# Leaf products of a fast-feedforward stage padded with zeros to the whole TensorE array

### Which function is being tuned?

```
def _fff(x, node_w, node_b, w1, b1, w2, b2):
    for _ in range(DEPTH):                      # DEPTH = 4
        pw = node_w[cur]
        score = jnp.einsum('nd,nd->n', xf, pw) + node_b[cur]
        cur = 2 * cur + 1 + (score >= 0).astype(jnp.int32)
    leaf = cur - N_NODES
    sel = jax.nn.one_hot(leaf, N_LEAVES, dtype=xf.dtype)
    hidden_all = jax.nn.relu(jnp.einsum('nd,ldh->lnh', xf, w1) + b1[:, None, :])   # h = 64
    hidden = hidden_all * sel.T[:, :, None]
    out = jnp.einsum('lnh,lho->no', hidden, w2) + sel @ b2
```

### Which lines change?

The tile of the hidden product's weights gets 128 instead of 64 columns, and the columns 64 to 127 are zeros. The product writes all 128 partitions of PSUM; the relu still reads the first 64. The output product contracts over all 128 rows instead of 65; rows 65 to 127 of both of its operands are zeros. The zeros are written once by VectorE before the first block. ScalarE's three operations of a block are as large as before.

```diff
-        wb1 = [cut(KD * LEAFW).rearrange("p (k n) -> p k n", k=KD) for _ in range(3)]
+        wb1 = [cut(KD * P).rearrange("p (k n) -> p k n", k=KD) for _ in range(3)]
...
                     for k in range(KD):
-                        mm = pe.matmul(ps[0:LEAFW, 2 + b % 2, 0:P], wb1[b % 3][:, k, :], xb_t[b % 2][:, k, :],
+                        mm = pe.matmul(ps[:, 2 + b % 2, 0:P], wb1[b % 3][:, k, :], xb_t[b % 2][:, k, :],
                                        start=(k == 0), stop=(k == KD - 1))
...
-                    pe.matmul(ps[:, 4 + b % 2, 0:D], hb[b % 2][0:LEAFW + 1, :], wb2[b % 3][0:LEAFW + 1, 0:D],
+                    pe.matmul(ps[:, 4 + b % 2, 0:D], hb[b % 2][:, :], wb2[b % 3][:, 0:D],
                               start=True, stop=True).then_inc(f["om"], 1)
...
-                    act.activation(wb1[b % 3][:, :, :].unsqueeze(2), leaf_w1[tab][:, :, bass.ds(leaf, 1), :], ACT.Copy)\
+                    act.activation(wb1[b % 3][:, :, 0:LEAFW].unsqueeze(2), leaf_w1[tab][:, :, bass.ds(leaf, 1), :], ACT.Copy)\
...
-                dve.memset(hb[0][LEAFW:LEAFW + 1, :], 1.0)
-                dve.memset(hb[1][LEAFW:LEAFW + 1, :], 1.0).then_inc(f["one"], 1)
+                for i in range(2):
+                    vlink(dve, dve.memset(hb[i][LEAFW:P, :], 0.0))
+                    dve.memset(hb[i][LEAFW:LEAFW + 1, :], 1.0)
+                for i in range(3):
+                    dve.memset(wb1[i][:, :, LEAFW:P], 0.0)
+                    ins = dve.memset(wb2[i][LEAFW:P, :], 0.0)
+                ins.then_inc(f["one"], 1)
```

### What did one profiled run look like?

The page is one execution under the profiler, slowest core; times in us unless marked ns, Lnnn a source line. Parts: engine busy times, 40 slices in busy tenths (PEclk is TensorE's granted clock), DMA queues, the critical chain, the costliest instruction groups (busy, mean ns, idle before and its releaser), DMA issues.

```text
span 2051.0 us, 23513 instructions
## 1 busy us (share of the span) xinstructions
PE 1642.9 (80%) x8319; PEld 883.4 (43%) x8319; DVE 1182.4 (58%) x2194; ACT 886.4 (43%) x1309; POOL 279.1 (14%) x346
## 2 busy tenths in 40 slices
PE   1799999997378659747999999986874888996887
PEld 1243333334134558623433333353354555664555
DVE  7498989975755400167898999755473222221222
ACT  1327777774235112112177777743621333342221
POOL 2001111100010020152000100100202602203000
PEclk7899999999679679968799999997885555556999
DMA  4823446100271335129022231009507544332000
GB/s 144 201 56 73 114 114 131 16 2 1 57 149 18 111 117 181 56 65 215 24 33 32 33 44 21 2 10 222 95 1 237 178 120 143 116 106 72 11 11 21
DMA packets 126981, 171.91 MB, mean 84 GB/s; under 512 B 22904, under 2 KB 92524, under 8 KB 126737
## 3 DMA queue, kind: packets, MB, share of 16 engines
q1 hardware_dynamic: 111440, 138.60, 29.0%
q0 software_dynamic: 15424, 31.80, 4.9%
HBM read 100.73 MB, written 69.29 MB: 83 GB/s over the span
## 4 chain that ended last, share of the span: by engine, by line
PE 55%; DVE 23%; issue 8%; DMA 7%; ACT 4%; POOL 2%; SPq 2%; POOLq 0%; ACTq 0%; DVEq 0%
PE ps L627 12%; DVE arena L1153 12%; PE ps L574 9%; PE ps L803 5%; PE ps L795 4%; PE ps L649 4%; PE ps L865 3%; PE ps L844 3%; PE ps L760 3%; PE ps L749 3%; PE ps L586 2%; ACT arena L974 2%; PE ps L785 2%; DMA arena<-leaf_in 1%; PE ps L494 1%
## 5 line engine op out<-in xcount | busy, mean ns | idle before, releaser
L1153 DVE TENSOR_REDUCE arena<-ps 128x2 f32<-128x1024 f32 (+2 forms) x800 | 675.1, 886 | 118.1 <-PE ps L574 65.0
L974 ACT ACTIVATE arena<-ps 128x1024 f32<-128x1024 f32 (+1 forms) x576 | 559.1, 1023 | 280.5 <-PE ps L649 278.2
L574 PE MATMUL ps<-k_stack,q_stack 48*128 48x512 f32 x1024 | 313.1, 486 | 69.4 <-DVE arena L1153 41.6
L627 PE MATMUL ps<-arena 128*32 128x512 f32 x2304 | 315.4, 620 | 4.0 <-ACT norm L966 2.5
L574 PEld LDWEIGHTS ps<-k_stack,q_stack 48*128 48x128 f32 x1024 | 127.2, 188 | 366.8 <-DVE arena L1153 313.4
L649 PE MATMUL ps<-q_stack,k_stack 50*128 50x512 f32 x1024 | 253.4, 434 | 4.7 <-DVE arena L1240 2.2
L1575 POOL DMA_DIRECT2D q_stack<-arena x128 | 66.0, 522 | 726.8 <-DVEq L1182 703.4
L649 PEld LDWEIGHTS ps<-q_stack,k_stack 50*128 50x128 f32 x1024 | 127.9, 189 | 50.3 <-ACT arena L974 32.0
L1461 DVE COPY arena<-ps 128x256 f32<-128x256 f32 x93 | 39.6, 426 | 163.7 <-PE ps L803 163.7
L494 PE MATMUL ps<-ident,norm 128*128 128x128 f32 x192 | 43.1, 388 | 109.4 <-DVE norm L1093 108.7
L803 PE MATMUL ps<-arena 65*128 65x256 f32 x186 | 113.4, 715 | 0.0
(11 more groups left out here) (223 smaller groups left out, 2064.4 us busy)
## 6 DMA issues: line engine op xcount, KB each, us to landing
arena<-in_moe_w SPq DMA_DIRECT2D x16, 1024.0 KB, 7.8
q_stack<-q_parts SPq DMA_DIRECT2D x192, 64.0 KB, 5.5
k_stack<-k_parts SPq DMA_DIRECT2D x96, 128.0 KB, 6.2
leaf_in<-arena POOLq DMA_DIRECT2D x3, 4096.0 KB, 17.0
arena<-q_parts SPq DMA_DIRECT2D x96, 128.0 KB, 5.0
arena<-leaf_in SPq DMA_DIRECT2D x45, 256.0 KB, 3.0
leaf_out<-arena SPq DMA_DIRECT2D x45, 256.0 KB, 2.2
q_parts<-arena SPq DMA_DIRECT2D x16, 512.0 KB, 8.7
```

Source lines behind the costliest of these rows:

```text
L574: mm = pe.matmul(ps[:, bank + c - first, :], queries(a, gi, j, False, qc * CH + qt * P, P), keys(a, gi, j, False, kc * CH, CH), start=True ...
L627: mm = pe.matmul(ps[32 * j:32 * j + 32, 4, :], va[:, t, h * VW:h * VW + 32], probs[n % 2][:, j, :], start=(kt == 0), stop=(kt == a.ktiles ...
L974: act.activation(probs[n % 2][0:a.krows, 2 * pr:2 * pr + 2, :], ps[0:a.krows, 2 * pr:2 * pr + 2, :], ACT.Exp, scale=scale)\
L1153: dve.tensor_reduce(dst, src, AX.X, ALU.max).then_inc(s["mfree"], 1)
```

### What were the times without the change?

| what | value |
|---|---|
| median of three runs | 2023.69 us |
| profiled execution, its own time | 2052.76 us |
| its span | 2051.0 us |
| TensorE busy / VectorE / ScalarE / GpSimd | 80% / 58% / 43% / 14% |
| mean granted clock of TensorE over the span | 0.837 |
| granted clock, 1600 to 1850 us (leaf blocks) | 0.50 |
| granted clock, 1900 to 1950 us (last attention) | 1.00 |
| L795, hidden product, 128 rows * 64 columns, x372 | 103.8 us busy |
| L803, output product, 65 rows * 128 columns, x186 | 113.4 us busy |
| L785, transposes, 128*128, x186 | 59.2 us busy |

### Faster or slower?

New time over old: 0.9709, so faster.

The changed kernel takes 1970.68 us (median of ten runs, 1961.51 to 1986.34). The kernel before, run beside it, takes 2036.42 us (2018.12 to 2058.64). The ratio is 0.9709, with a 95% interval from 0.966 to 0.9757. The ratio is taken over the executions in the faster of two states alone, where it comes to about 59 us; the medians lie 66 us apart. The profiled execution took 1965.89 us; its span is 1964.1 us.

What follows compares the result with a forecast made beforehand. The prediction took TensorE at clock 0.50 as the leaf stage's limit, then ScalarE after the change. Gain 93 x (2.63 - 1.65) = 91 us, less about 13; 2023.7 - 78 gives 1945 us, range 1918 to 1995.

Steps and rivals of the forecast that it cites:

- TensorE was the limit, at its low clock: Leaf stage: TensorE busy all 50.00 us at clock 0.50; its chain alone takes 2.63 us a block, 245 us for 93.
- The clock rises because the array is filled: Leaf stage: both products use half the array; filling it, 2.20 of 2.63 us, lifts the clock to 1.00 soon after the start.
- Half the time per block, 1.3 to 1.45 us, with weight loads exposed: Leaf block: at clock 1.00 TensorE would need about half of 2.63 us, exposed weight loads included.
- 0.20 us more if the clock had stayed: Counter-case, hidden product: clock stays 0.50, wider weight loads add 93 x 0.20 = 19 us, 2043 us; chance of within 2%: 0.19.
- ScalarE ends the block at 1.65 us: Leaf block: ScalarE's 0.67, 0.61 and 0.36 us give 1.64, say 1.65, without waiting for TensorE; gain 91 us.
- The 0.67 us from the output product to ScalarE's first copy: Leaf block: time from output product's end to first weight copy, claimed to be mostly the load of the leaf's number.
- About 13 us off for late loads and clock dips: Leaf stage: estimated deduction from the 91 us gain for late input transfers, cold start and clock falling back during ScalarE waits.

### Why was the prediction right in direction and range, and where it missed?

The main cause: with a hidden product of 64 columns and an output product of 65 rows TensorE ran the stage of 93 leaf blocks at a granted clock of 0.50 (1.2 GHz), although the profile shows it busy without a pause. With both filled to 128 the clock is 0.98 from 1600 to 1650 us, unchanged transposes go from 422 to 273 ns, and the stage from 265.4 to 180.7 us. With the wider tiles and memsets alone the kernel took as long as before (ratio 1.0007), so the shapes of the products do it. In the profile of that run the clock rose late in the stage, which took 240.8 us, so the gain in the stage is 60 us against one execution with the old shapes and 85 against the other.

**TensorE was the limit, at its low clock: right.** It was busy for all 50.00 us from 1700 to 1750 us, and the chain of waits of a block held nothing else.

**The clock rises because the array is filled: right in effect, too simple in its reason.** Filling both products was not needed. With the hidden product alone at 128 columns the ratio was 0.9703, with the output product alone at 128 rows 0.9767 and at 96 rows 0.9774. With 65 columns and 65 rows, where hardly more of the array is used, the one run took 1977.94 us, against 2017.76 at the lowest for the kernel before. That run also ended stalls between the products. So it stays possible that the use of the array over time decides, stalls included; stalls alone do not, as the clock rose with them in place (96 and 128 rows). What exactly is counted stays open.

The Trainium skill, page "TensorE: Matmul & The Clock Gate", Part 1, section "What's actually happening", says that the gate is set by how busy the engine has been recently. The traces do not agree if busy is read as the profile's busy time. The first row below is of the kernel before, where the clock stays at 0.50 in this execution; the second is of the run with 96 rows, just as busy, and there the clock of the next 20 us was 0.92.

```profile
1720.00:1740.00 20.00, 20.00 (x62) 12.75 (x61) 5.96 (x14) 7.55 (x24) 0.00 (x0) 0.50 0.35 106
```

```profile
1680.00:1700.00 20.00, 20.00 (x61) 12.73 (x62) 6.51 (x16) 7.08 (x22) 0.75 (x1) 0.50 0.39 115
```

The profile's busy time holds the stalls as well, so it does not say how much the array itself worked.

**Half the time per block, 1.3 to 1.45 us, with weight loads exposed, and 0.20 us more if the clock had stayed: wrong in size, and in sign for the second.** The excess in the old block was not the weight loads. At the same clock of 0.50 a block fell from 2.63 to 2.13 us, so even with the clock unchanged 93 x 0.50 = 46 us would have been saved (an estimate from these two). In the old block the weight loads of the 64-column product and of the output product behind it each stood behind 0.33 us of idle, as these rows of the kernel before show:

```profile
1642.98 0.50 PEld L803 LDWEIGHTS ps<-arena 65*128 65x128 f32 x2 [0.33 <-issue]
...
1644.56 0.71 PEld L795 LDWEIGHTS ps<-arena 128*64 128x64 f32 x4 [0.33 <-issue]
```

At the full clock it is 0.17 us, and with 65 columns or more the output product's load follows without it. So at the full clock TensorE needs 1.12 us, not 1.3. The Trainium skill, page "TensorEngine Tiling (Array Packing)", section "Key Properties", says that a change of the tiling mode drains the engine. The trace agrees as far as these 0.33 and 0.17 us on either side of the 64-column product go; that they are a change of mode is not shown.

How the 85 us divide can only be bounded, as the clock can't be held. With 64 columns and 128 rows, the stalls kept and the clock mostly up, the stage took 195.1 us, 70 us less than the 265.4. The stalls alone are worth the 46 us of the estimate above. Each taken alone, the clock is thus the larger part; the two overlap, since a stall is shorter at the full clock.

**ScalarE ends the block at 1.65 us: wrong in size, and in the changed kernel it was the loaded rows that most often ended the wait.** The 0.67 us from the output product to ScalarE's first copy held more than the read of the leaf's number. Where ScalarE had no one to wait for, only 0.37 to 0.39 us lay before that copy, and its copies followed at 1674.45, 1675.70 and 1676.96 us, 1.26 us a block, in these rows of the changed kernel's timeline:

```profile
1674.45 0.31 ACT L1015 ACTIVATE arena<-arena 128x128 f32 x1 [0.70 <-PE ps L803]
...
1675.70 0.31 ACT L1015 ACTIVATE arena<-arena 128x128 f32 x1 [0.37 <-issue]
...
1676.96 0.31 ACT L1015 ACTIVATE arena<-arena 128x128 f32 x1 [0.39 <-issue]
```

ScalarE came back as a limit only when the rows came in time: with a third tile for them TensorE stood still 30 times, 9.7 us in all, ahead of the hidden product, which needs ScalarE's copies.

**About 13 us off for late loads and clock dips: the term that was far too small.** SyncE issues the next load only behind a store, which waits for VectorE's copy of an output. With two tiles for the rows, the load then lands late: TensorE waited 49.3 us for rows inside the stage, where it had waited 13.4. The clock also falls back in such waits, to 0.77 from 1650 to 1700 us, where one of them is 9.6 us long, at the first change of trees. With a third tile, which changes nothing but how early a load can be issued, the waits fell to 11.6 us, all at that change of trees, the stage to 145.3 us and the kernel to 1932.44 us.

**The two last errors cancelled.** The forecast takes 91 - 13 = 78 us off the stage of 265.4 us, which leaves 187 us, and 180.7 was measured. In the forecast 13.4 + 13 = 26 us of that are waits for rows, cold start and dips of the clock, and 161 us the rest. Measured are 49.3 us of waits and 131.4 us for the rest, 1.41 us for each of the 93 blocks. The stage came out near for the wrong reasons, and that was luck.

**1945 us forecast, 1970.68 measured: the base was mixed.** The saving was read from a profiled execution of 2052.76 us, in which the clock was 0.50 in the whole stage, and then taken from a median of 2023.69 us. With the old shapes the clock sometimes rises late in the stage: in the run with wider tiles alone it was 0.97 from 1800 us on, the stage took 240.8 us, and the span was 2023.7 us. Such an execution has less to gain: 240.8 - 187 = 54 us by the forecast's own stage, and 2023.69 - 54 gives 1970 us (an estimate, as it takes that run for the kernel before). Profile to profile the change saved 87 us; by the ratio it saved 59 us.

### What carries over to other kernels?

Where TensorE is busy without a pause and its granted clock is still 0.50, try the product's shape before the schedule: zeros that fill columns or rows cost no array time here. At the full clock the median hidden product took 273 ns with 64 columns and 275 with 128, the output product 382 ns with 65 rows and with 128. A product of 64 columns among full ones is worth widening past 64 even at the same clock (2.63 to 2.13 us a block). When such a change speeds an engine up, look at once at how deep the loads behind it are buffered, and take a saving that was read from one execution only from the time of that execution.

### What did the runs show of the hardware that was not expected?

- With a single column of zeros, 65 instead of 64, the stage took 186.4 us in the one run, against 265.4 and 240.8 us in the two profiles with the old shapes.
- Rows of zeros alone lifted the clock (96 or 128 instead of 65), with the 64-column product untouched: 1.00 from 1620 to 1640 us with 96 rows and from 1640 to 1660 us with 128.
- The 64-column product stalled its neighbours by 0.33 us a load at clock 0.50, and 0.17 us at 1.00; per block that is 0.50 us (2.63 - 2.13) and 0.33 us (1.43 - 1.10).
- With the old shapes the clock can be at 0.50 for the whole stage or for 200 us of it: the spans were 2051.0 us in the kernel before and 2023.7 us with the wider tiles alone, two programs that take the same time (ratio 1.0007). Executions of the kernel before went from 2017.76 us at a mean clock of 0.860 to 2065.33 us at 0.830.
